# Two heads take turns by two blocks, and the second head's operands are made without transfers

## The diff under test

- Heads 0 and 1 now take turns by two blocks in the first eight steps; steps 8 to 15 are as before.
- Head 1: its parts are made in four groups of half a tensor by GpSimd (`split_next(0)` to `(3)`, the first ahead of `split_far`). Groups 0 to 2 are turned by TensorE in the startup and in step 0 (`turn_next`) and copied by ScalarE straight to `k_hl[1]` and `q_hl[1]` (`take_next`, six copies of 512 columns between the first exponentials). Group 3 goes through the preparation unit in step 1, and VectorE copies it straight to `q_hl[1]`. The preparation of step 0 and the 16 transfers for head 1 are gone.
- Heads 2 to 7: five transfers in place of eight for each half (`SPREADS`), three of them over 64 partitions; the order of the groups in `q_hl` and `k_hl` changes with it.
- Masks: VectorE makes tiles 0 to 3, 5, 13 and 15 (7 in place of 10), GpSimd nine (4, 6 to 12 and 14), in place of six, right behind its splits. The buffers and the order of the loads follow.
- VectorE takes copies from step 1 on in place of step 4, one less than `DVE_UNITS` names in steps 1, 3, 9 and 10.

```diff
-    BLOCKS = [(h, i) for h, i0 in ((0, 0), (1, 0), (0, 4), (1, 4)) for i in range(i0, i0 + 4)]
+    BLOCKS = [(h, i) for h, i0 in ((0, 0), (1, 0), (0, 2), (1, 2)) for i in range(i0, i0 + 2)]
+    BLOCKS += [(h, i) for h in range(2) for i in range(4, NB)]
...
-    PREP_STEPS = {1: (0, 1), 2: (11, 13)}
+    FAR_STEP = 1
+    PREP_STEPS = {2: (11, 13)}
...
-    SCARCE = 4
+    BUSY = (FAR_STEP, 3, 9, 10)
 
     def by_dve(s, u):
-        return s >= SCARCE and u in DVE_UNITS[s % len(DVE_UNITS)]
+        units = DVE_UNITS[s % len(DVE_UNITS)]
+        return s > 0 and u in (units[1:] if s in BUSY else units)
...
-        DVE_MASKS = tuple(range(8)) + (NT - 3, NT - 1)
-        POOL_MASKS = tuple(t for t in range(8, NT) if t not in DVE_MASKS)
+        DVE_MASKS = tuple(range(4)) + (5, NT - 3, NT - 1)
+        POOL_MASKS = tuple(t for t in range(4, NT) if t not in DVE_MASKS)
...
         def adj_buffer(t):
-            return t % 4 if t < 8 else t % 2
+            return t if t < 4 else 3 if t in DVE_MASKS else POOL_MASKS.index(t) % 2
...
+        SPREADS = ((0, 0, 2, 0), (0, 2, 2, 0), (1, 0, 2, 2), (1, 2, 1, 3), (1, 3, 1, 2))
+        SPREAD = 16 * len(SPREADS)
...
-                for dst, groups in ((q_hl[h % 2], Q_GROUPS), (k_hl[h % 2], K_GROUPS)):
-                    for g, r in enumerate(groups):
-                        sp.dma_start(dst[g * HD:(g + 1) * HD, i * CH:(i + 1) * CH].bitcast(F32),
-                                     staging(h, i)[r * HD:(r + 1) * HD, :].bitcast(F32)).then_inc(replicated, 16)
+                for dst, row, groups, src in SPREADS:
+                    sp.dma_start((q_hl, k_hl)[dst][h % 2][row * HD:(row + groups) * HD, i * CH:(i + 1) * CH].bitcast(F32),
+                                 stage[:][src * HD:(src + groups) * HD, :].bitcast(F32)).then_inc(replicated, 16)
...
-            for t in range(4, 8):
+            for t in (4, 6, 5):
                 load_adj(t)
-            replicate(1, 0)
-            replicate(1, 1)
-            load_adj(8)
-            load_adj(9)
             load_qk(2)
...
-            for t in range(10, NT):
+            for t in (7, 8, 9, 10, 13, 11, 12, 14, 15):
                 load_adj(t)
...
+            def split_next(j):
+
+                src, _, hi, lo = next_part(j)
+                if j == 0:
+                    pool.wait_ge(k_in[0], 16)
+                elif j == 2:
+                    pool.wait_ge(q_in[0], 16)
+                elif j == 3:
+                    pool.wait_ge(first_filled, 2)
+                nc.gpsimd.tensor_scalar(hi, src, 1.0, 0.0, ALU.mult, ALU.add).then_inc(hi_made, 1)
+                pool.wait_ge(hi_made, j + 1)
+                nc.gpsimd.tensor_tensor(lo, src, hi.bitcast(F32), ALU.subtract).then_inc(parts_made, 1)
...
+            split_next(0)
             split_far()
-            split(1)
-
-            pool.wait_ge(*mask_ready(7))
+            for j in range(1, 4):
+                split_next(j)
+
             for t in POOL_MASKS:
                 make_mask(t)
-            pool.wait_ge(replicated, 256)
             split(2)
...
+            def turn_next(j):
+
+                pe.wait_ge(parts_made, j + 1)
+                if j:
+                    pe.wait_ge(next_taken, 2 * j)
+                for t in range(8):
+                    bank = (turn_ps[2][:], wh_bank[3])[t // 4]
+                    mm = pe.transpose(bank[:, (t % 4) * P:(t % 4 + 1) * P].bitcast(F32R),
+                                      next_part(j)[1][:, t, :, :].rearrange("p a b -> p (a b)"), ident_r[:])
+                mm.then_inc(next_filled, 1)
...
             turn_first(2, turn_banks)
+            turn_next(0)
             scores(0, 0, *unit("qk", 0, 0))
             scores(0, 1, *unit("qk", 0, 1))
             pe.wait_ge(far_lo, 1)
             turn_first(3, turn_banks)
-            for s, c in ((0, 2), (0, 3), (1, 0), (1, 1)):
-                scores(s, c, *unit("qk", s, c))
+            turn_next(1)
+            scores(0, 2, *unit("qk", 0, 2))
+            turn_next(2)
+            scores(0, 3, *unit("qk", 0, 3))
+            scores(1, 0, *unit("qk", 1, 0))
+            scores(1, 1, *unit("qk", 1, 1))
...
-                if u == 5:
-                    prep(0, *unit("prep", 0), 2)
...
+            def take_next(j):
+
+                dst, c0 = (k_hl[1], j * CH) if j < 2 else (q_hl[1], 0)
+                act.wait_ge(next_filled, j + 1)
+                for h, bank in enumerate((turn_ps[2][:], wh_bank[3])):
+                    nc.scalar.copy(dst[:, c0 + h * 512:c0 + (h + 1) * 512], bank).then_inc(next_taken, 1)
...
+                take_next(0)
                 act.wait_ge(first_filled, 4)
...
-            for i in range(QT):
-                exp_tile(unit("qk", 0, 2 * i + 1)[1], 0, i)
+            take_next(1)
+            exp_tile(unit("qk", 0, 1)[1], 0, 0)
+            take_next(2)
+            exp_tile(unit("qk", 0, 3)[1], 0, 1)
...
-                nc.vector.tensor_copy(staging(h, i), score_ps[:, slot, :]).then_inc(unit_emptied, 1)
+                dst = stage[:] if h > 1 else q_hl[1][:, CH:N]
+                nc.vector.tensor_copy(dst, score_ps[:, slot, :]).then_inc(unit_emptied, 1)
...
-            prep(0)
```

More of the change, by code:

```diff
@@ L99, in build @@
     PREPS = {k: (h, i) for h, ks in PREP_STEPS.items() for i, k in enumerate(ks)}
+    PREPS[FAR_STEP] = (1, 1)
     def units_of(k):
@@ L111, in units_of @@
         return [a for a in u if a[0] != "qk" or a[1] < STEPS]
-    UNITS = [("qk", 0, c) for c in range(SU)] + [("qk", 1, c) for c in range(SU)] + [("prep", 0), ("qk", 2, 0), ("qk", 2, 1)]
+    UNITS = [("qk", 0, c) for c in range(SU)] + [("qk", 1, c) for c in range(SU)] + [("qk", 2, 0), ("qk", 2, 1)]
     UNITS += [u for k in range(1, STEPS) for u in units_of(k)] + [("fin", STEPS)]
@@ L197, in build @@
             k_hl = [sb0(f"k_hl{b}", [P, N], F32R) for b in range(2)]
+            with ExitStack() as early:
+                next_parts = early.enter_context(nc.sbuf_tensor("next_parts", [P, 3 * NT // 2, 4, HD], F32R))
             pt = sb0("pt", [P, NT, QB])
@@ L306, in first_part, with next_part @@
             return src, dst[:, :, rows[0], :], dst[:, :, rows[1], :]
-        def staging(h, i):
-            return parts[0][:].rearrange("p a r d -> p (a r d)") if (h, i) == (1, 1) else stage[:]
+        def next_part(j):
+            half = slice((j % 2) * (NT // 2), (j % 2 + 1) * (NT // 2))
+            n = 1 if j < 2 else 0
+            rows = (slice(0, 4, 2), slice(1, 4, 2)) if n else (slice(0, 2), slice(2, 4))
+            if j < 3:
+                dst = next_parts[:, j * (NT // 2):(j + 1) * (NT // 2), :, :]
+            else:
+                dst = parts[1][:]
+            src = raw[1][n][:, half, :].rearrange("p (a b) d -> p a b d", b=1).broadcast_to([P, NT // 2, 2, HD])
+            return src, dst, dst[:, :, rows[0], :], dst[:, :, rows[1], :]
+        SPREADS = ((0, 0, 2, 0), (0, 2, 2, 0), (1, 0, 2, 2), (1, 2, 1, 3), (1, 3, 1, 2))
+        SPREAD = 16 * len(SPREADS)
         def stand(engine, passed):
@@ L546, in split @@
                     dst = parts[i]
-                    if h == 1:
-                        pool.wait_ge(first_filled, 4 if i == 0 else 2)
+                    if h == 2 and i == 0:
+                        pool.wait_ge(first_filled, 4)
+                    elif h == 2:
+                        pool.wait_ge(unit_filled, unit("prep", FAR_STEP)[1] + 1)
                     else:
@@ L657, in scores @@
                     pe.wait_ge(far_q, 2)
+                elif head_of(s) == 1 and s == FIRST_STEP[1] and c == 0:
+                    pe.wait_ge(next_taken, 6)
                 elif head_of(s) and s == FIRST_STEP[head_of(s)] and c == 0:
-                    pe.wait_ge(replicated, head_of(s) * 256)
+                    pe.wait_ge(replicated, (head_of(s) - 1) * 2 * SPREAD)
                 for i in range(CH // 512):
```

8 lines of the change are left out of this document (3 added, 5 removed).

## The program it belongs to

```python
def _L0_gnn_ref(x1, x2, v, adj):            # x1 = x
    q = x1.reshape(n, 8, -1).transpose(1, 0, 2) * SCALE
    k = x2.reshape(n, 8, -1).transpose(1, 0, 2)
    vv = v.reshape(n, 8, -1).transpose(1, 0, 2)
    scores = jnp.einsum('hnd,hmd->hnm', q, k)
    scores = jnp.where(adj > 0, scores, NEG_FILL)
    attn = jax.nn.softmax(scores, axis=-1)
    out = jnp.einsum('hnm,hmd->hnd', attn, vv)
...
x = _layernorm(x + _L0_gnn_ref(x, L0_gnn_x2, L0_gnn_v, adj), axis=-1)
x = _layernorm(x + _L1_gnn_ref(x, adj, L1_gnn_W), axis=-1)
```

## Where the time went without the edit

| | |
|---|---|
| median of 3 runs | 734.45 us (734.15 to 734.49) |
| profiled execution | 734.95 us, its span 733.2 us |
| TensorE busy | 707.1 us, 96% of the span |
| VectorE, ScalarE, GpSimd busy | 609.8, 578.9 and 152.0 us |
| mean granted clock of TensorE | 0.991 of full speed |
| attention, from the first scores to the last value products | 12.8 to about 543 us |

### Its profile

How to read it: one execution, slowest core, us unless ns; L and a number is a source line. 1 busy time by engine, 2 the same in 40 slices (tenths; PEclk the granted TensorE clock), 3 DMA queues, 4 the chain that set the end, 5 groups by cost and what they waited for, 6 DMA issues and landing times. The chain is left out here.

```text
span 733.2 us, 16215 instructions
## 1 busy us (share of the span) xinstructions
PE 707.1 (96%) x6120; PEld 564.1 (77%) x6120; DVE 609.8 (83%) x1073; ACT 578.9 (79%) x891; POOL 152.0 (21%) x192
## 2 busy tenths in 40 slices
PE   6899999999999999999999999999999999999995
PEld 5667777777877777877777787787666999999985
DVE  4987898889889888988988888899948868869787
ACT  4799988989989999998999899999969954625032
POOL 2229971100110110010011011110360222222221
PEclk8999999999999999999999999999999999999999
DMA  9984337520271245027124202566600000000001
GB/s 305 296 198 134 119 114 198 96 25 1 59 202 16 44 116 117 1 59 201 16 59 127 62 1 59 115 133 131 141 2 1 1 1 2 1 29 1 29 1 59
DMA packets 91180, 60.03 MB, mean 82 GB/s; under 512 B 79072, under 2 KB 83424, under 8 KB 89056
## 3 DMA queue, kind: packets, MB, share of 16 engines
q1 hardware_dynamic: 89040, 58.47, 31.3%
q10 hardware_dynamic: 2064, 0.52, 0.4%
HBM read 25.43 MB, written 10.49 MB: 49 GB/s over the span
## 5 line engine op out<-in xcount | busy, mean ns | idle before, releaser
L680 PE MATMUL turn_ps<-ident,prob 128*128 128x128 f32 x2048 | 260.8, 273 | 0.0
L919 ACT ACTIVATE prob<-prob,neg_max 128x2048 f32<-128x2048 f32 x128 | 258.9, 2026 | 1.8 <-DVE neg_max L1118 1.8
L680 PEld LDWEIGHTS turn_ps<-ident,prob 128*128 128x128 f32 x2048 | 237.0, 141 | 26.2 <-issue 0.6
L927 ACT COPY pt<-turn_ps 128x512 f32<-128x512 f32 x392 | 211.8, 603 | 43.9 <-PE turn_ps L680 43.1
L662 PE MATMUL score_ps<-k_hl,q_hl 128*128 128x512 f32 x512 | 186.2, 445 | 8.2 <-DVE neg_max L1118 5.8
L1118 DVE CUSTOM_DVE_ANT_0 prob<-score_ps,mask,neg_max 128x1024 f32<-128x1024 f32 x128 | 164.4, 1284 | 34.7 <-PE score_ps L662 20.2
L1118 DVE CUSTOM_DVE_ANT_0 prob<-score_ps,mask 128x1024 f32<-128x1024 f32 x128 | 155.9, 1218 | 8.6 <-PE score_ps L662 8.3
L750 PE MATMUL o_ps<-pt,raw_v 128*32 128x256 f32 x2048 | 125.0, 382 | 1.1 <-DVE pt L1149 0.6
L662 PEld LDWEIGHTS score_ps<-k_hl,q_hl 128*128 128x128 f32 x512 | 78.0, 192 | 42.9 <-DVE neg_max L1118 29.0
L750 PEld LDWEIGHTS o_ps<-pt,raw_v 128*32 128x32 f32 x2048 | 59.2, 109 | 59.5 <-issue 24.7
L1149 DVE COPY pt<-turn_ps 128x512 f32<-128x512 f32 x120 | 78.4, 684 | 13.9 <-PE turn_ps L680 12.5
(11 more groups left out here) (130 smaller groups left out, 565.1 us busy)
## 6 DMA issues: line engine op xcount, KB each, us to landing
adj_in<-in_adj SPq DMA_DIRECT2D x12, 1024.0 KB, 5.4
mask_kept<-mask SPq DMA_DIRECT2D x16, 512.0 KB, 4.6
q_hl<-stage SPq DMA_DIRECT2D x52, 128.0 KB, 2.4
k_hl<-stage SPq DMA_DIRECT2D x52, 128.0 KB, 2.4
attn<-in_adj SPq DMA_DIRECT2D x4, 1024.0 KB, 9.1
x_raw<-in_x SPq DMA_DIRECT2D x1, 2048.0 KB, 8.7
raw_q<-in_x SPq DMA_DIRECT2D x6, 256.0 KB, 7.5
raw_k<-in_x SPq DMA_DIRECT2D x6, 256.0 KB, 7.4
```

What stands on the lines that cost most here:

```text
L680: mm = pe.transpose(turn_ps[bank_of(s, u)][:, j * P:(j + 1) * P], prob[:, (s % 2) * QT + i, (g * TG + j) * P:(g * TG + j + 1) * P], ident[:])
L919: nc.scalar.activation(prob[:, slot, :], prob[:, slot, :], ACT.Exp, bias=neg_max[:, r, 1:2], scale=-1.0, accum_out=row_sum[:, r:r + 1]).th ...
L927: nc.scalar.copy(pt[:, g * TG:(g + 1) * TG, i * P:(i + 1) * P], turn_ps[bank_of(s, u)][:].rearrange("p (a b) -> p a b", a=TG)).then_inc(ac ...
```

## Expected

TensorE was taken as the bound, busy nearly throughout, so gains exist only where steps exceed its pitch. Start +0.5, steps 9 and 10 -1.1, spreading -1.9 sum to -2.5 us: 734.45 to 731.95, range 730.2 to 734.1.

## Measured

The edit hardly moved the run time (-0.43%).

The changed kernel takes 731.06 us (median of 5 runs, 730.32 to 731.34) against 734.33 us (734.05 to 734.49) before: a ratio of 0.9957, with an interval of 0.9943 to 0.997. That is 3.3 us faster, where 2.5 were forecast.

What follows compares the result with a forecast made beforehand.

Steps and rivals of the forecast that it cites:

- the places that the steps' list gave: Three places over TensorE's pitch: the start (steps 1 to 3), steps 9 and 10, the step two ahead of each new head.
- The meeting at the start: VectorE's subtractions take turns with GpSimd's split; first scores 2.0 us late, with the transposes ahead of them.
- Step 0: Lag grows to 2.8 us, masks 2 and 3 add 1.6, removed work takes 2.4; step 1's values about 2.2 late.
- the start's term: Startup through steps 1 to 3: 2.2 us late less 1.7 back, 0.5 slower; bounds 1.0 faster, 2.0 slower.
- The forecast's rule: A VectorE mask waits until GpSimd's mask quarter in hand is done: 1.47 and 1.73 us in place of 1.22.
- Steps 1 to 3: TensorE sets the pace, taking back 2.8 us less 1.1 that ScalarE keeps: 1.7 us comes back.
- GpSimd's nine masks: 36 mask quarters from 23 on end near 97.6, the last due at about 104.6; hidden at no cost.
- Steps 9 and 10: One copy each to ScalarE, 0.65 us, and masks 13 and 15 waiting less, 0.45: 1.1 gained, bounds 0.6 and 1.5.
- The spreading: Five DMAs for eight ahead of new heads, last issued 1.8 us earlier: 1.9 us gained, bounds 0 and 2.2.
- the first rival: The wider transfers land no sooner, the term of 1.9 us is gone: 733.85 us; chance 0.22.
- The second: Rival that GpSimd and VectorE hardly meet: -4.7 us, 729.75, half of it 730.9; chance 0.15.
- The third: Rival that the start's lag isn't taken back, steps 1 to 3 staying at 28.36 us: 735.65 us; chance 0.08.

Runs made afterwards that it cites:

- copies stay: Changed kernel with VectorE keeping all three copies in steps 9 and 10, as in the kernel before: 731.55 us, ratio 0.9962.
- no early copies: Changed kernel with all copies of steps 1 to 3 left to ScalarE, VectorE copying only from step 4 on: 731.47 us, ratio 0.9963.
- early preparations: Changed kernel with the preparations of heads 3 to 7 two steps earlier, two pairs of VectorE's work exchanged: 730.35 us, ratio 0.9947.
- the two more masks: Changed kernel with VectorE's mask operation done a second time, into an unused tile, ahead of masks 2 and 3 in step 0: 734.97 us, ratio 1.0012.
- idle transposes: Kernel before with 24 transposes of the identity added on TensorE where the change puts its 24: 735.76 us, ratio 1.0013.
- the parts late: Changed kernel with GpSimd making head 0's far parts first and head 1's parts behind them: 730.89 us, ratio 0.9954.

## Review

### Why the prediction was right in its sum and wrong in two of its terms

**What bounds the kernel.** Right in the main. The gains lie in the places that the steps' list gave, though the third hardly moved, and behind step 55 the kernels with the same preparations took the same time within 0.2 us. The start was read wrongly in one point: between 30.38 and 58.74 VectorE makes three masks and one preparation and not eight and two, and it has gaps from 51.6 on. So its relief could only shorten steps 1 and 2 (9.08 and 9.30 us).

**The meeting at the start.** Right in kind, with 2.0 forecast. VectorE's second subtraction took 1.76 us and its third 1.10, and the first scores came 1.55 us late (13.30 - 7.79 = 5.51 us behind the first subtraction, before 12.79 - 8.83 = 3.96). By the rule of the Trainium skill that the prediction weighed (SBUF — State Buffer, section "SBUF: two separate sides") the second subtraction waits for all of GpSimd's subtraction; the rows agree, and they show turns: GpSimd's subtraction, begun at 7.90, took 1.72 instead of 1.29, as VectorE's first one ran until 8.48, and VectorE's second, begun at 8.41, took 1.07 more than before.

**Step 0.** This step failed, and with it the start's term: the growth to 2.8 us by way of ScalarE's copies, the 0.8 for each of masks 2 and 3, and what was taken off VectorE. The lag at mask 3 was 24.71 - 7.79 = 16.92 against 24.57 - 8.83 = 15.74, 1.18 us: it didn't grow. Mask 2 lost nothing, as it ended before GpSimd's first quarter began, and mask 3 lost 0.45; in three variants (copies stay, no early copies, early preparations) both lost nothing, though both ran beside a mask quarter of GpSimd. The forecast's rule, that a mask waits until the quarter in hand is done, is wrong: in those runs it was the quarter that took 2.35 to 2.47 us instead of 1.92. Of the two masks that the rule was read from, only the one of 1.47 ran beside a quarter; the one of 1.73 at 107.39 ran beside a subtraction for head 2's parts that GpSimd had begun at 107.30. And what I took off only ahead of the scores of step 2 also stands ahead of step 1's values: the preparation's cast at 28.45, which took VectorE 1.13 us up to mask 4 at 29.58 and held the scores of 29.72, is gone. So V1 is 1.18 + 0.45 - 1.13 = 0.50 us late, as measured (22.04 for 21.55), instead of 2.2.

**Steps 1 to 3.** The mechanism was right: TensorE's pace holds once VectorE has fewer masks, and 2.14 us came back up to step 5 (32.31 for 34.45), where I had 1.7. All of it lies in steps 1 and 2 (8.30 and 7.94 us, the pace that the prediction had for them). The scores behind step 4's values start at 56.06 for a forecast of 59.2. Undoing order and masks made this stretch 3.1 us longer. That ScalarE keeps 1.1 was too much: steps 3 and 4 take 16.07 us in both kernels, 0.7 over the 7.43 + 7.94 of the later steps, and the values of step 4 take 2.27 us instead of 1.93 there. That these 0.7 are ScalarE's is shown in part: the values of step 4 wait for its copies, 0.46 us in the kernel before and 0.07 in the changed one, and with all copies on ScalarE the two steps took 0.48 more. The term is 0.50 - 2.14 = -1.65 instead of +0.5, outside its bound of 1.0 faster. My expectation that part of any lag comes back was a wrong reading of this term, as the two more masks showed: what comes back is the work taken off steps 1 to 4, and not the lag.

**GpSimd's nine masks.** They cost nothing, as forecast. They started at 22.68 (23 forecast), the last quarter ended at 96.24 (97.6 forecast), and no step waited for one.

**Steps 9 and 10.** Right: 1.34 us gained, 1.1 forecast; 0.6 is the copy and 0.76 what masks 13 and 15 lost before. Step 10 takes 9.02 us, as forecast.

**The spreading.** This step failed by its size. Of the two readings in the prediction the first rival's holds: the wider transfers land no sooner. Between steps 11 and 55, five transfers instead of eight gained 0.3 us in the kernel before and lost 0.25 in the changed one. I had taken the gaps between transfers as what limited them; the row of 93% busy at 207 GB/s said otherwise. The sign of being wrong that the prediction named, the six steps still at 8.2 to 8.6, came: they take 8.37, 8.17, 8.21, 8.24, 8.25 and 8.15. The wait itself was where I saw it, and two steps more distance took it away ahead of heads 3 to 7. The 0.49 us that this stretch gained lie mostly in one step, 22, which is 8.17 long here and was 8.57 in the kernel before, 8.45 in it with idle transposes and 8.29 with five transfers; whether they are the change's stays open.

**The rivals.** The first holds for its term. The second, that the engines hardly meet, is half right: they meet at the subtractions, and hardly at the masks. The third is wrong: VectorE lost work in steps 1 to 4 and TensorE set the pace.

The two errors, 2.15 us too slow at the start and 1.4 too fast at the spreading, cancelled for the most part. That the time came within 0.9 us of the forecast is luck, and says little for the steps.

### What to carry to other kernels

Before pricing a wait of a new neighbour, list what the same edit takes off the engine ahead of the same point; here both stood on VectorE ahead of step 1's values, and only one was counted. Merging transfers gained nothing here, where the bytes already kept the queues busy: look at GB/s and busy share in the stretch, and move the issue earlier instead. Where a table of step starts shows a few tenths over pitch at a repeated place, distance is the test that tells a wait from a busy engine.

### What the runs showed of the hardware

- When VectorE's mask (2,048 columns, int32 to bf16) and GpSimd's mask quarter run side by side, mostly GpSimd pays: its quarters took 2.16, 2.35, 2.46 and 2.77 us instead of 1.92, and VectorE's masks 1.22 to 1.67. Beside GpSimd's rounding and subtraction of parts the one that begins second pays. With the parts late, mask 2, begun at 20.78 behind a subtraction begun at 20.63, took 2.21 us and the subtraction its 1.28; a rounding begun at 17.02 behind mask 1, begun at 16.61, took 1.60 us instead of 0.62.
- Two masks of VectorE in a row beside GpSimd's quarters took 1.22 and 1.63, then 1.58 and 1.62 us, in the run with two more; the quarters took up to 2.77.
- SP's issues got longer with the transfers: of the five, the first two took 1.14 us and the last three 3.15, 1.05 each, where each of eight took 0.61. The last issue ends 4.3 us after the first begins instead of 5.0, and the last landing comes no sooner (6.96 us for 6.94).
- Four copies of 512 columns moved to ScalarE in steps 1 and 2 cost those steps nothing and the two behind them 0.48 us; at pitch ScalarE is 6.92 of 7.43 us busy.
- Where a trace's first record of the granted clock comes late, at 14.95 in one run here, the profile shows 1.00 ahead of it, but matmuls of 512 columns started 0.43 us apart there and 0.23 behind it.
